# Exponentiating a block's product adjacency by one ScalarE instruction of 3328 elements, in place of four of 832 in four turns, in a graph attention kernel

## The chip, the cores and the metric

One Trainium2 chip; the kernel runs on all 8 of its cores, each with its own part of the output rows. The time is that of the slowest core, in microseconds (us) of the device. The engines are written as in the profile: PE (TensorE, PEld its weight loads), DVE (VectorE), ACT (ScalarE), POOL (GpSimd) and SP (SyncE, which issues the DMAs). Cores 0 to 3 are one die, 4 to 7 the other.

## The reference

Two layers over a graph of 3327 nodes with 128 features and a weighted adjacency `adj`. The first is a normalised aggregation; the second, in which nearly all of the time goes, is an attention of 128 heads over feature vectors of length 8:

```
h = relu(layernorm(x))
q = (h @ Wq.T).reshape(d, n, 8);  k, v likewise        # d = 128 heads, n = 3327
a = einsum('dnm,dmh' ...)                              # q k^T * scale, per head
a = softmax(a + adj + adj, axis=2)
out = einsum('dnm,dmh->dnh', a, v)
x = x + out.reshape(n, 8 * 128) @ Wo.T
```

The adjacency enters each score twice, and it is the same for all heads. So exp(score + 2 adj) can be made as exp of a sum, or as the product exp(score) * exp(2 adj), where the second factor is computed once and used by every head.

## The kernel before

Each core attends with 16 heads (`OWN`) over all queries, and with a small remainder. Queries are cut into 8 blocks (`BLOCKS`) of 416 (`NB`). The work is a sequence of 129 turns (`turns`): in each block one turn for each of the 16 heads, and in the first block one narrow turn more (`EXTRA` wide). A turn has 13 steps (`S`); a step takes two chunks of 128 keys against the block's queries, so its tile is 128 x 832 (2 x 416).

Nine steps of a turn are sums ("s" in `KINDS = "ssspssspssspp"`) and four are products ("p"):

- A sum step: PE makes the scores (L853), DVE adds them to twice the adjacency (L919, into `at_sum`), and ACT exponentiates three steps at once (L961, 128 x 2496).
- A product step: PE makes the scores (L853), ACT exponentiates them out of PSUM (L956, into `at_single`, 128 x 832), and POOL multiplies them by the exponentiated adjacency (L832).

PE then multiplies all of it with the values (L876). The order on ACT is fixed by `plan.exp_order`, in which a product stands ahead of the sum unit that surrounds it; in a turn ACT does product of step 3, sums 0 to 2, product of step 7, sums 4 to 6, products of steps 11 and 12, sums 8 to 10. The order on PE is written out by hand: scores run 10 steps ahead of the values (`SCORE_LEAD`). There are three score tiles in PSUM (`SCORES = 3`), so the scores of step n wait until those of step n - 3 are read: by DVE (`added`) if that was a sum, by ACT (`exped`) if it was a product. All engines work through their lists in order.

The adjacency of a block lies in one of two tiles, `adj[b % 2]` (in the profile `all_adj` and `heads_adj`), 26 chunks of 416. The last 8 chunks belong to the products. They are loaded in the first turns of the block before, and ACT must have exponentiated them, in place, by the time POOL comes to the block's first product (it waits for `adj_exped` at four per block). In the kernel before, `exp_adjacency(b + 1, i)` (L935) does this in four instructions of two chunks each (128 x 832). For the first block they lie ahead of the attention (L521), for the second in the narrow turn, where ACT has short instructions. For the third to the eighth block they stand in four turns near the end of the block before, one a turn (its last turn has none), between the exponentials of the product steps 11 and 12. The turn numbers below count from 0: block 1 is turns 17 to 32, and the four instructions for block 2 lie in turns 28 to 31.

Of the kernel before, what the change touches and what calls it, by code (L numbers as in the profile page):

```python
# [23 lines left out]
ACT = mybir.ActivationFunctionType  # L24
# [11 lines left out]
C = -(-N // P)  # L36
# [23 lines left out]
S = C // PAIR  # L60
# [226 lines left out]
PRODUCT_LOADS, SUM_LOADS = 16 * KINDS.count("p"), 16 * KINDS.count("s")  # L287
# [408 lines left out]
def attend(nc, adj_t, wo, qp_d, kp_d, v_d, o_d, keep):  # L696

    with ExitStack() as ctx:
        s = Scope(nc, ctx, "at")
        plan = Steps()  # L700
        adj = keep["adj"]
        product_loaded, sum_loaded = keep["product_adj_loaded"], keep["sum_adj_loaded"]
# [7 lines left out]
        adj_exped = keep["adj_exped"]  # L710
# [31 lines left out]
        first_product_chunk = PAIR * (S - plan.products)  # L742

        def slot(n):
            product, i, place = plan.slot[n]
            return (singles if product else sums)[i][:, place, :, 0:turns[n // S][2]]

        def adjacency(n):
            b, _, w = turns[n // S]
            pair = plan.pair[n % S]  # L750
            return adj[b % 2][:, PAIR * pair:PAIR * (pair + 1), 0:w]

        def scores_of(n):
            return score[n % SCORES][:, :, 0:turns[n // S][2]]
# [172 lines left out]
        @block.scalar  # L927
        def _(act):
            def exp_adjacency(b, i):

                if i == 0:
                    act.wait_ge(product_loaded[b % 2], PRODUCT_LOADS * (b // 2 + 1))
                j0 = first_product_chunk + PAIR * i
                tile = adj[b % 2][:, j0:j0 + PAIR, :]
                act.activation(tile, tile, ACT.Exp, scale=2.0).then_inc(adj_exped, 1)  # L935

            narrow_units, units_of_turn = 0, len(plan.units) // len(turns)
            for u in plan.exp_order:
                steps = plan.units[u]
                n = steps[0]  # L940
                t = n // S
                b, w = turns[t][0], turns[t][2]
                early = t + 1 + plan.products - plan.first_turn[b + 1] if 0 < b < BLOCKS - 1 else -1
                if early >= 0 and early < plan.products and n % S == S - 1:
                    exp_adjacency(b + 1, early)
                if w == EXTRA:

                    narrow_units += 1
                    if narrow_units > units_of_turn - plan.products:
                        exp_adjacency(b + 1, narrow_units - 1 - units_of_turn + plan.products)  # L950
                product, i, _ = plan.slot[n]
                if product:
                    act.wait_ge(scored, n + 1)
                    if plan.tenant[n] is not None:
                        act.wait_ge(used, plan.used(plan.tenant[n]))
                    act.activation(slot(n), scores_of(n), ACT.Exp).then_inc(exped, 1)  # L956
                else:
                    act.wait_ge(added, plan.of_kind(steps[-1], False))
                    tile = sums[i][:, 0:len(steps), :, 0:w]
                    tile = tile.rearrange("p s c n -> p (s c) n")  # L960
                    act.activation(tile, tile, ACT.Exp).then_inc(exped, 1)  # L961
# [376 lines left out]
```

## Time and profile before

| | |
|---|---|
| median of 3 runs | 1406.22 us (1405.83 to 1407.28) |
| the profiled execution | 1416.51 us |
| its span, slowest core (core 6) | 1414.7 us |
| its spans over the cores | 1399.1 to 1414.7 us |
| busy shares on core 6 | PE 96%, ACT 93%, DVE 90%, POOL 74% |
| the attention's share | from about 119 us to 1385 us of the span |

The span runs from the first to the last instruction of a core. Start times count from its beginning. A busy share is the union of an engine's instructions; PE's ends are modelled, and instructions that follow each other on ACT overlap by about 0.1 us, so that the distance from start to start, not the duration, says what an instruction costs its engine. PEclk is the clock that was granted to TensorE, as a share of 2.4 GHz.

### The profile page before, as it was taken

The page shows a single profiled execution, that of the slowest core. Times are in us where ns is not written, and L with a number is a line of the kernel's source. Part 1 is how long each engine was busy: PE and PEld are TensorE (multiplying, and loading weights), DVE is VectorE, ACT ScalarE, POOL GpSimd, SP SyncE. Part 2 cuts the span into 40 slices and gives each one's busy share as a digit, 9 for nine tenths or more (in the row PEclk, how much of TensorE's full clock was granted, in tenths as well). Part 3 has the DMA queues.
Part 4 walks back from the last instruction along what each step waited for, and adds up shares of the span by engine and source line. Part 5 has one row for each costly group of instructions (what it writes and reads, how often), then busy time and mean ns, then how long its engine had stood idle before and what let it go on. Part 6 is the DMA issues. An engine that isn't in the chain of part 4 may idle for free. (4 is left out here: it accounts for less than half of the span.)

```text
span 1414.7 us, 49066 instructions; the slowest of 8 cores (1399.1 to 1414.7 us)
## 1 busy us (share of the span) xinstructions
PE 1353.8 (96%) x21041; PEld 803.1 (57%) x21041; DVE 1278.8 (90%) x1454; ACT 1311.3 (93%) x1040; POOL 1053.8 (74%) x549
## 2 busy tenths in 40 slices
PE   6897999999999999999999999999999999999997
PEld 2443566556655665566655665565556655555555
DVE  6868999899999999999999999999989999999894
ACT  5177999999999999999999999999999999999992
POOL 0034788878877887788878888788878887798883
PEclk9998999999999999999999999999999999999889
DMA  9887444444442544434543444345433454345671
GB/s 288 268 212 180 128 111 123 107 105 113 120 128 69 131 122 111 106 97 122 132 102 94 122 112 129 86 109 131 116 104 97 113 130 115 88 102 104 134 129 23
DMA packets 106867, 173.80 MB, mean 123 GB/s; under 512 B 34133, under 2 KB 80525, under 8 KB 105877
## 3 DMA queue, kind: packets, MB, share of 16 engines
q1 hardware_dynamic: 97429, 166.15, 45.1%
q0 software_dynamic: 9216, 4.44, 2.6%
q8 instruction: 170, 2.79, 0.9%
q14 instruction: 52, 0.43, 0.1%
HBM read 155.08 MB, written 15.47 MB: 121 GB/s over the span
## 5 line engine op out<-in xcount | busy, mean ns | idle before, releaser
L961 ACT ACTIVATE at_sum<-at_sum 128x2496 f32<-128x2496 f32 (+1 forms) x387 | 883.5, 2283 | 0.3 <-DVE at_sum L919 0.3
L853 PE MATMUL at_score<-heads_q,heads_k 128*32 128x416 bf16 (+1 forms) x13416 | 808.5, 344 | 14.8 <-ACT at_single L956 6.7
L853 PEld LDWEIGHTS at_score<-heads_q,heads_k 128*32 128x32 bf16 x13416 | 536.0, 142 | 424.1 <-issue 258.9
L876 PE MATMUL at_acc<-at_sum,heads_v 128*9 128x416 f32 (+1 forms) x4644 | 687.8, 516 | 11.8 <-ACT at_sum L961 9.6
L832 POOL TENSOR_TENSOR at_single<-at_single,all_adj 128x832 f32<-128x832 f32 (+1 forms) x260 | 506.9, 1970 | 132.9 <-ACT at_single L956 132.9
L919 DVE SCALAR_TENSOR_TENSOR at_sum<-all_adj,at_score 128x832 f32<-128x832 f32 (+1 forms) x585 | 558.5, 1008 | 40.8 <-PE at_score L853 34.0
L832 POOL TENSOR_TENSOR at_single<-at_single,heads_adj 128x832 f32<-128x832 f32 x256 | 511.0, 2028 | 111.3 <-ACT at_single L956 111.2
L919 DVE SCALAR_TENSOR_TENSOR at_sum<-heads_adj,at_score 128x832 f32<-128x832 f32 x576 | 557.0, 1017 | 40.8 <-PE at_score L853 34.0
L956 ACT ACTIVATE at_single<-at_score 128x832 f32<-128x832 f32 x516 | 433.4, 861 | 13.8 <-PE at_score L853 13.6
L876 PE MATMUL at_acc<-at_single,heads_v 128*9 128x416 f32 (+2 forms) x2580 | 412.8, 446 | 0.0
L876 PEld LDWEIGHTS at_acc<-at_sum,heads_v 128*9 128x9 f32 x4644 | 161.9, 91 | 77.8 <-ACT at_sum L961 49.5
L876 PEld LDWEIGHTS at_acc<-at_single,heads_v 128*9 128x9 f32 x2580 | 113.7, 92 | 27.0 <-issue 1.5
L906 DVE COPY at_o<-at_acc 128x416 f32<-128x416 f32 (+1 forms) x126 | 73.2, 581 | 0.0
L475 PE MATMUL pr_psum<-pr_w,pr_h_t 128*128 128x512 f32 (+5 forms) x96 | 42.3, 602 | 4.9 <-DMA pr_w<-w 2.0
L446 POOL MEMSET all_joined_rows<- 128x128 f32 x4 | 1.0, 373 | 55.8 <-POOLq L121 55.8
L211 PE MATMUL ag_acc<-ag_a_in,all_adj 128*128 128x443 f32 x52 | 25.6, 575 | 14.3 <-DMA heads_adj<-a_out 14.3
L451 POOL TENSOR_TENSOR heads_adj<-pr_restq,heads_adj 128x1024 bf16<-128x1024 f32 (+2 forms) x4 | 8.5, 2131 | 35.0 <-ACT heads_adj L526 35.0
L475 PEld LDWEIGHTS pr_psum<-pr_w,pr_h_t 128*128 128x128 f32 (+2 forms) x96 | 17.5, 187 | 28.6 <-issue 24.3
L211 PEld LDWEIGHTS ag_acc<-ag_a_in,all_adj 128*128 128x128 f32 x52 | 10.2, 202 | 25.4 <-DMA heads_adj<-a_out 16.5
L211 PE MATMUL ag_acc<-heads_adj,all_adj 128*128 128x443 f32 x48 | 23.2, 567 | 0.0
L229 ACT ACTIVATE all_adj<-all_joined_rows,ag_stats 128x128 f32<-128x128 f32 x26 | 8.2, 389 | 9.9 <-DVE ag_stats L255 9.9
L211 PEld LDWEIGHTS ag_acc<-heads_adj,all_adj 128*128 128x128 f32 x48 | 9.7, 201 | 9.7 <-issue 9.7
(123 smaller groups left out, 268.6 us busy)
## 6 DMA issues: line engine op xcount, KB each, us to landing
heads_k<-k_parts_scratch SPq DMA_DIRECT2D x129, 468.0 KB
all_adj<-adj_t SPq DMA_DIRECT2D x52, 416.0 KB, 6.0
heads_adj<-adj_t SPq DMA_DIRECT2D x52, 416.0 KB, 5.9
heads_v<-v_scratch SPq DMA_DIRECT2D x129, 117.0 KB
heads_q<-q_parts_scratch SPq DMA_DIRECT2D x128, 58.5 KB
attended_scratch<-at_o SPq DMA_DIRECT2D x448, 14.6 KB
all_joined_rows<-attended_scratch POOLq DMA_DIRECT2D x6, 576.0 KB, 8.1
pr_w<-w SPq DMA_DIRECT2D x6, 512.0 KB, 8.7
```

The costliest lines, as they stand in the source:

```text
L211: last = pe.matmul(acc[side][:, 0:LOCAL], h[:, j, :], a_of(side, j, j + 1)[:, 0, :], start=(j == 0), stop=(j == C - 1))
L229: last = act.activation(h[:, j, :], x_sb[:, j, :], ACT.Identity, bias=stats[:, 0, j:j + 1])
L446: pool.memset(value[c][:, :, H:VW], 1.0).then_inc(ones_set, 1)
L451: pool.tensor_tensor(part(kind, c, 2), by_head(rest[kind], n), part(kind, c, 1), ALU.subtract).then_inc(part3[kind], 1)
L475: last = pe.matmul(to, tokens, weights, start=(side == 0), stop=(side == 1))
L832: pool.tensor_tensor(slot(n), slot(n), adjacency(n), ALU.mult).then_inc(multiplied, 1)
L853: last = pe.matmul(score[n % SCORES][row:row + STRIP, parity, 0:w], keys[:, PAIR * plan.pair[step] + parity, row:row + STRIP], q[t % KQV][ ...
L876: last = pe.matmul(acc[t % 2][row:row + VW, a:a + w // cuts], v[t % KQV][:, PAIR * plan.pair[n % S] + parity, :], slot(n)[:, parity, a:a + ...
L906: dve.tensor_copy(o[t % 2][:, 0:w], acc[t % 2][:, 0:w]).then_inc(kept, 1)
L919: dve.scalar_tensor_tensor(out=slot(n), in0=adjacency(n), scalar=2.0, in1=scores_of(n), op0=ALU.mult, op1=ALU.add).then_inc(added, 1)
L956: act.activation(slot(n), scores_of(n), ACT.Exp).then_inc(exped, 1)
L961: act.activation(tile, tile, ACT.Exp).then_inc(exped, 1)
```

## The change

From the third block on, the four instructions of 832 elements become one of 3328, over the same 8 chunks, in place. It stands where the last of the four stood: between the products of steps 11 and 12, in the last turn but one of the block before (turns 31, 47, 63, 79, 95 and 111). It raises `adj_exped` by four, so POOL's waits stay. The second block keeps its four instructions in the narrow turn, the first its own. The work per element is the same.

```
+            def exp_all_adjacency(b):
+                act.wait_ge(product_loaded[b % 2], PRODUCT_LOADS * (b // 2 + 1))
+                tile = adj[b % 2][:, first_product_chunk:C, :]
+                act.activation(tile, tile, ACT.Exp, scale=2.0).then_inc(adj_exped, plan.products)
...
                 early = t + 1 + plan.products - plan.first_turn[b + 1] if 0 < b < BLOCKS - 1 else -1
-                if early >= 0 and early < plan.products and n % S == S - 1:
-                    exp_adjacency(b + 1, early)
+                if early == plan.products - 1 and n % S == S - 1:
+                    exp_all_adjacency(b + 1)
```

On ACT, in turn 28, an instruction falls out (the same in turns 29 and 30). Before, with the numbers of the buffers:

```order
L961 ACTIVATE at_sum1<-at_sum1 128x2496 [waits at_added]
L956 ACTIVATE at_single0<-at_score0 128x832 [waits at_used,at_scored]
L935 ACTIVATE all_adj0<-all_adj0 128x832 [waits heads_product_adj_loaded0]
L956 ACTIVATE at_single1<-at_score1 128x832 [waits at_used,at_scored]
L961 ACTIVATE at_sum2<-at_sum2 128x2496 [waits at_added]
```

After (the lines are six numbers further on):

```order
L967 ACTIVATE at_sum1<-at_sum1 128x2496 [waits at_added]
L962 ACTIVATE at_single0<-at_score0 128x832 [waits at_used,at_scored]
L962 ACTIVATE at_single1<-at_score1 128x832 [waits at_used,at_scored]
L967 ACTIVATE at_sum2<-at_sum2 128x2496 [waits at_added]
L962 ACTIVATE at_single2<-at_score2 128x832 [waits at_used,at_scored]
```

Products 11 and 12 now follow each other. On ACT in turn 31, before:

```order
L956 ACTIVATE at_single0<-at_score0 128x832 [waits at_used,at_scored]
L935 ACTIVATE all_adj0<-all_adj0 128x832
L956 ACTIVATE at_single1<-at_score1 128x832 [waits at_used,at_scored]
L961 ACTIVATE at_sum3<-at_sum3 128x2496 [waits at_added]
L956 ACTIVATE at_single2<-at_score2 128x832 [waits at_used,at_scored]
```

and after:

```order
L962 ACTIVATE at_single0<-at_score0 128x832 [waits at_used,at_scored]
L941 ACTIVATE all_adj0<-all_adj0 128x3328 [waits heads_product_adj_loaded0]
L962 ACTIVATE at_single1<-at_score1 128x832 [waits at_used,at_scored]
L967 ACTIVATE at_sum3<-at_sum3 128x2496 [waits at_added]
L962 ACTIVATE at_single2<-at_score2 128x832 [waits at_used,at_scored]
```

The long instruction stands ahead of product 12, which reads `at_score1`. PE's own order isn't changed. At this place it reads so in the kernel before, where the second `at_exped` wait is that for product 12, since the scores of the next turn's step 2 need its score tile:

```order
L853 MATMUL at_score0<-heads_q2,heads_k2 32x416 [waits at_exped]
L853 MATMUL at_score0<-heads_q2,heads_k2 32x416 x7
L853 MATMUL at_score1<-heads_q2,heads_k2 32x416 [waits at_exped]
L853 MATMUL at_score1<-heads_q2,heads_k2 32x416 x7
L876 MATMUL at_acc1<-at_single4,heads_v1 9x416 [waits at_exped,at_multiplied]
```

All that PE has behind that wait, value products too, is queued behind it.

## Rows read from the trace of the kernel before

**Rows 1.** Spans and mean granted clock of two cores.

```profile
core 0: 1399.1 us, clock 0.994
core 6: 1414.7 us, clock 0.983
```

**Rows 2.** One stretch, core 6: busy PE, PEld, DVE, ACT, POOL; PEclk, DMA share, GB/s.

```profile
1000.00:1100.00 100.00, 97.52 (x1632) 57.79 (x1628) 93.33 (x102) 100.00 (x77) 79.58 (x42) 1.00 0.40 104
```

**Rows 3.** ACT's groups by form, core 6: busy, mean ns | idle before.

```profile
L961 ACT ACTIVATE at_sum<-at_sum 128x2496 f32<-128x2496 f32 x384 | 881.2, 2295 | 0.3 <-DVE at_sum L919 0.3
L956 ACT ACTIVATE at_single<-at_score 128x832 f32<-128x832 f32 x512 | 431.9, 865 | 12.6 <-PE at_score L853 12.4
L935 ACT ACTIVATE heads_adj<-heads_adj 128x832 f32<-128x832 f32 x16 | 14.3, 897 | 0.0
```

**Rows 4.** ACT over time, core 6: start, length, instruction.

```profile
419.16 0.85 ACT L956 ACTIVATE at_single<-at_score 128x832 f32<-128x832 f32 x1
...
429.49 0.85 ACT L956 ACTIVATE at_single<-at_score 128x832 f32<-128x832 f32 x1
...
439.82 1.61 ACT L956 ACTIVATE at_single<-at_score 128x832 f32<-128x832 f32 x2
441.31 2.30 ACT L961 ACTIVATE at_sum<-at_sum 128x2496 f32<-128x2496 f32 x1
443.49 0.87 ACT L956 ACTIVATE at_single<-at_score 128x832 f32<-128x832 f32 x1
...
449.37 1.61 ACT L956 ACTIVATE at_single<-at_score 128x832 f32<-128x832 f32 x2
```

**Rows 5.** All engines around turn 31's L935, core 6; idle and releaser in brackets.

```profile
430.23 0.90 ACT L935 ACTIVATE all_adj<-all_adj 128x832 f32<-128x832 f32 x1
431.03 0.86 ACT L956 ACTIVATE at_single<-at_score 128x832 f32<-128x832 f32 x1
431.94 0.59 PE L853 MATMUL at_score<-heads_q,heads_k 128*32 128x416 bf16 x8 [0.25 <-ACT at_single L956]
434.21 0.89 PE L876 MATMUL at_acc<-at_sum,heads_v 128*9 128x416 f32 x8 [0.28 <-ACT at_sum L961]
```

**Rows 6.** POOL over time, core 6, first product with block 2's adjacency.

```profile
444.64 2.00 POOL L832 TENSOR_TENSOR at_single<-at_single,all_adj 128x832 f32<-128x832 f32 x1
```

**Rows 7.** Core 4: PE's wait in the first layer, then two stretches by engine.

```profile
29.59 1.78 PE L211 MATMUL ag_acc<-ag_a_in,all_adj 128*128 128x443 f32 x2 [2.24 <-DMA heads_adj<-a_out]
...
29.70:33.10 3.40, 3.40 (x5) 1.67 (x6) 3.10 (x5) 1.74 (x5) 0.00 (x0) 0.50 0.98 318
33.20:36.60 3.40, 3.40 (x11) 1.71 (x10) 3.06 (x6) 1.07 (x5) 0.00 (x0) 1.00 0.97 330
```

**Rows 8.** Core 2: the same wait, and the stretch behind it.

```profile
20.16 1.01 PE L211 MATMUL ag_acc<-ag_a_in,all_adj 128*128 128x443 f32 x2 [2.33 <-DMA heads_adj<-a_out]
...
21.50:24.70 3.20, 3.20 (x6) 1.55 (x5) 3.03 (x4) 1.87 (x7) 0.00 (x0) 0.50 1.04 339
```

**Rows 9.** Core 1: the same wait, and the stretch behind it.

```profile
21.16 1.01 PE L211 MATMUL ag_acc<-ag_a_in,all_adj 128*128 128x443 f32 x2 [2.27 <-DMA heads_adj<-a_out]
...
21.20:24.50 3.30, 3.30 (x9) 1.77 (x10) 2.24 (x4) 1.20 (x5) 0.00 (x0) 1.00 0.98 301
```

**Rows 10.** Core 0: a longer and a shorter wait of PE, with the stretches behind.

```profile
63.70 0.33 PE L481 MATMUL pr_psum<-all_ident,pr_h 128*128 128x128 f32 x1 [2.96 <-DVE pr_h L594]
...
64.00:67.30 3.30, 2.92 (x5) 1.36 (x5) 3.09 (x12) 0.00 (x0) 0.00 (x0) 0.50 1.05 320
...
1368.19 0.89 PE L876 MATMUL at_acc<-at_sum,heads_v 128*9 128x416 f32 x8 [2.00 <-ACT at_sum L961]
...
1369.60:1373.00 3.40, 2.42 (x35) 1.57 (x28) 1.52 (x5) 0.42 (x1) 0.00 (x0) 1.00 0.02 5
```

**Rows 11.** Core 6: turn 122, at a lower clock, and turn 121.

```profile
1311.20:1322.40 11.20, 11.20 (x168) 6.17 (x164) 9.62 (x11) 9.98 (x9) 8.92 (x5) 0.81 0.34 85
1301.70:1311.20 9.50, 9.46 (x168) 5.84 (x159) 9.17 (x11) 9.50 (x8) 8.75 (x6) 0.98 0.74 118
```

## The prediction

> **What bounds the kernel now.** I first read the spans of the cores [rows 1], to know which core ends last and at what clock: core 6, at 1414.7 us, while core 0 with nearly the full clock ends at 1399.1 us. The median of the runs shown is 1406.22 us and the profiled execution took 1416.51 us; the sums below are differences, made on the profiled one, and carried over to the median. Then I read the busy times of a stretch of the attention [rows 2]. ACT is busy for all of its 100 us, PE for 97.5, DVE for 93.3, POOL for 79.6. The groups of ACT by form [rows 3] say the same of the whole: 0.3 us of idle time ahead of all 384 sum units, and 12.6 us ahead of 512 products. ACT's list is the bound, and PE is close behind it.
>
> ACT over time [rows 4] gives the prices. From one product of step 11 to the next a turn with an L935 takes 429.49 - 419.16 = 10.33 us, a turn without one 449.37 - 439.82 = 9.55 us. So each of the small instructions costs ACT, and with it the kernel, 0.78 us, though it lasts 0.897 us [rows 3]: neighbours overlap by 0.12 us. The reader is to see there that nothing hides it, and so that time saved on ACT should come off the end, six times over.
>
> How close PE is, a turn under a lower clock shows [rows 11]. At 0.81 of the clock PE is busy all of the 11.20 us and ACT only 9.98: PE is the bound there. 11.20 x 0.81 = 9.07 us is what PE needs for a turn at full clock, against the 9.55 us that ACT gives it. It has 0.48 us to spare in a turn.
>
> **Part one, what ACT saves.** Each of the six blocks loses four instructions of 0.78 us, 3.12 us, and gets one of 3328 elements. The trace has none of that length. A sum unit of 2496 elements costs 443.49 - 441.31 = 2.18 us from start to start [rows 4], so an element costs (2.18 - 0.78) / 1664 = 0.84 ns, and the long one 0.78 + 2496 x 0.84 ns = 2.88 us. By durations [rows 3] it is 0.897 + 2.097 = 2.99 us, less 0.12 of overlap, the same. The saving is 3.12 - 2.88 = 0.24 us; with the 0.80 us from start to start that one L935 shows [rows 5] it is 3.20 - 2.87 = 0.33 us. If nothing of the fixed part were saved it would be nothing. I take 0.25 us, six times: 1.5 us. Bounds: 0 and 2.0 us.
>
> **Part two, what it makes wait.** On ACT product 12 is queued behind the long instruction. Behind product 12 PE waits with the scores of step 2 of the next turn, and in order behind these with all its other work. Before, this wait was 0.25 us [rows 5]: PE was ahead and was stopped until product 12 was done. Now ACT comes to product 12 by 2.88 - 0.78 = 2.10 us later, and PE can't use that time, since its place in its list is the same. PE stands still for 0.25 + 2.10 = 2.35 us, in six places of each core. DVE has two steps to do meanwhile and then stands too; POOL finishes product 11.
>
> Does ACT pay for this standstill? From the end of product 12 on, every engine is where it was before in its list, or further. PE stands at the same scores, DVE has nothing left over, POOL has multiplied product 11 earlier relative to it. ACT has the sum unit of steps 8 to 10 before it, long ready, of 2.18 us, and PE makes the scores for ACT's following product meanwhile. So at full clock it costs ACT nothing: in turns 28 to 31 as they are, PE is stopped at the same place and ACT goes on without a gap. If that cover is gone, the bound is the whole 2.10 us each time. In the three turns that lose their L935, products 11 and 12 follow each other as they do at 439.82, a row that stands for most turns [rows 4]. POOL's first product with the new adjacency starts at 444.64 [rows 6]. The long instruction starts where the last small one did, 430.23 [rows 5], and so ends at 433.1, with over 11 us to spare; the DMAs of the loads don't move.
>
> **Part three, the clock.** PE's waits in this trace can be put beside the clock that follows them. A wait of 2.24 us on core 4 is followed by 3.4 us at 0.50, which is the 1.2 GHz level, and then the full 2.4 GHz again [rows 7]. One of 2.33 us on core 2 is followed by 0.50 too [rows 8]; one of 2.27 us on core 1 isn't [rows 9]. A wait of 2.96 us is followed by 0.50; one of 2.00 us at the end of the attention isn't [rows 10], and that one stands for six, on cores 0 to 5, of 2.00 to 2.09 us. The new standstill of 2.35 us lies just where both were seen: two of three near it fell. Against it, PE is busier around the new waits than in the first layer. I take that half of the six on a core are followed by a stretch of 3.4 us at 1.2 GHz.
>
> In such a stretch PE does 1.7 us less work. What it can make up is its own waiting: 0.28 us at the end of the sum unit just behind [rows 5], or at most the 0.48 us of a turn [rows 11]. The rest arrives at ACT, which has lost it for good, as it has no slack to win back. That is between 1.7 - 0.48 = 1.2 and 1.7 - 0.28 = 1.4 us; with none made up, 1.7. I take 1.3 us. Three times it is 3.9 us.
>
> **Sum.** -1.5 + 3.9 = +2.4 us: 1418.9 us for an execution like the profiled one, 1408.6 us for the median. So the predicted time is slightly above that of before, inside what a measurement of this kernel tells from no change, 0.2% or 2.8 us. With two drops a core it is +1.1, with four +3.7 us, which counts as slower; and the core that ends last is rather one with many.
>
> **Rivals.**
> - No drop of the clock. For it: six waits of 2.00 to 2.09 us and one of 2.27 us without one. Against it: 2.24 and 2.33 us with one. Then only the saving is left, 1406.2 - 1.5 = 1404.7 us, inside 0.2%; only with the larger bound and luck is it faster by more. The Trainium skill, "TensorE: Matmul & The Clock Gate", section "Why this matters for your kernels", names idle gaps between bursts of matmuls as what costs the clock, from a length on that is above this standstill's; by that rule this rival holds. Rows 7 and 8 show shorter waits that were followed by the low level, so the trace doesn't bear the rule out as a safe side.
> - Every standstill drops the clock. The mechanism is the same; it decides this way if 2.35 us is enough wherever it falls. 6 x 1.3 - 1.5 = +6.3 us, 1412.5 us. For it speaks only that its wait is longer than the two that fell; against it core 1.
> - PE doesn't come back in time though the clock stays: ACT runs dry behind product 12. This decides if the scores for the next product aren't made within the 2.18 us of the sum unit. At worst the 2.10 us are paid in full, 6 x 2.10 - 1.5 = +11.1 us, 1417.3 us. Against it: the same wait of PE in four turns of every block, with ACT busy for all of [rows 2].
> - It saves nothing, because the fixed part isn't saved, and the clock holds: 1406.2 us.
>
> **Chances.** Two to four drops a core 0.50, of it 0.20 slower by over 0.2% and 0.30 within. No drop 0.30, of it 0.27 within and 0.03 faster. Every one drops 0.10, slower. ACT runs dry 0.05, slower. No saving and no drop 0.05, within. Together: faster 0.03, same 0.62, slower 0.35. The range reaches from the no-drop case with a larger saving, 1404.0 us, to the case of six drops, 1412.5 us; left out are the dry ACT, and the far ends of both others.
>
> **What the changed profile would show.** Right: six L941 instructions of about 2.99 us; 9.55 us from product 11 to product 11 in turns 28 to 30 and 9.55 + 2.88 = 12.43 us in turn 31; PE idle for about 2.35 us ahead of the scores at product 12's end; behind some of them, not all, a stretch of 3.4 us at 0.50, with gaps on ACT ahead of products that add up to about 1.3 us. Wrong: a granted clock of 1.00 through all of the attention on core 0 (then the time is near 1404.7 us); gaps on ACT where the clock is full; or drops much longer than 3.4 us, each of which would cost twice as much.

## The result: 0.35% slower, and the profile after

| | before | changed |
|---|---|---|
| median | 1406.03 us (1405.25 to 1407.28, 8 runs) | 1410.65 us (1409.96 to 1414.84, 8 runs) |
| profiled execution | 1416.51 us | 1409.96 us |
| slowest core's span in it | 1414.7 us | 1408.0 us |

The ratio is 1.0035, with a 95% interval from 1.0026 to 1.0044: slower by 4.9 us (the medians lie 4.6 us apart), clearly more than the 0.2% that can be told from no change. All ratios and medians here and below leave out the executions in the slow state, in which a die ran at a lower clock and took some per cent longer. The two profiled executions can't be set against each other as a whole. That of before lost time on cores 6 and 7 in stretches at 0.81 late in the attention [rows 1, 11], which the changed kernel's happened not to have.

The spans and clocks of four cores of the changed kernel, beside [rows 1]:

```profile
core 0: 1406.4 us, clock 0.986
core 2: 1404.6 us, clock 0.985
core 5: 1408.0 us, clock 0.985
core 7: 1402.7 us, clock 0.987
```

Core 0 ended at 1399.1 us before. Its mean clock is now lower, 0.986 against 0.994.

ACT's groups by form on core 5, the slowest (busy, mean ns | idle before), answer to [rows 3]:

```profile
L967 ACT ACTIVATE at_sum<-at_sum 128x2496 f32<-128x2496 f32 x384 | 881.4, 2295 | 0.3 <-DVE at_sum L919 0.3
L962 ACT ACTIVATE at_single<-at_score 128x832 f32<-128x832 f32 x512 | 429.1, 865 | 8.4 <-PE at_score L853 8.2
L941 ACT ACTIVATE all_adj<-all_adj 128x3328 f32<-128x3328 f32 x3 | 8.9, 2983 | 0.0
L941 ACT ACTIVATE heads_adj<-heads_adj 128x3328 f32<-128x3328 f32 x3 | 8.9, 2980 | 0.0
L935 ACT ACTIVATE heads_adj<-heads_adj 128x832 f32<-128x832 f32 x4 | 3.6, 895 | 0.0
```

The long instruction, now there six times, lasts 2.98 us, where 2.99 was worked out. The small ones of the narrow turn are left.

ACT over time on core 0, in turn 31 and behind it (start, length), answers to [rows 4]:

```profile
423.08 2.98 ACT L941 ACTIVATE all_adj<-all_adj 128x3328 f32<-128x3328 f32 x1
425.95 0.86 ACT L962 ACTIVATE at_single<-at_score 128x832 f32<-128x832 f32 x1
426.69 2.30 ACT L967 ACTIVATE at_sum<-at_sum 128x2496 f32<-128x2496 f32 x1
428.87 0.87 ACT L962 ACTIVATE at_single<-at_score 128x832 f32<-128x832 f32 x1
```

From start to start the long one costs 425.95 - 423.08 = 2.87 us. Behind it ACT goes on without a gap: the sum unit takes its 2.18 us. This is the one standstill of core 0 in which the clock held. The next one, a block later, reads:

```profile
582.30 2.30 ACT L967 ACTIVATE at_sum<-at_sum 128x2496 f32<-128x2496 f32 x1
585.53 0.86 ACT L962 ACTIVATE at_single<-at_score 128x832 f32<-128x832 f32 x1 [0.94 <-PE at_score L853]
586.29 2.29 ACT L967 ACTIVATE at_sum<-at_sum 128x2496 f32<-128x2496 f32 x1
588.63 0.86 ACT L962 ACTIVATE at_single<-at_score 128x832 f32<-128x832 f32 x1
```

The same sum unit, and behind it ACT is dry for 0.94 us, waiting for PE's scores. From start to start this sum unit takes 585.53 - 582.30 = 3.23 us in place of 2.18, and the next one 588.63 - 586.29 = 2.34 us. Together ACT loses 1.05 + 0.16 = 1.21 us behind this standstill. The two stretches behind these standstills, by engine (PE, PEld, DVE, ACT, POOL, then PEclk), show the difference:

```profile
427.00:430.30 3.30, 3.01 (x52) 1.62 (x56) 2.04 (x2) 3.30 (x3) 2.36 (x2) 1.00 0.03 7
582.60:585.90 3.30, 3.30 (x32) 1.19 (x36) 1.02 (x1) 2.37 (x2) 1.87 (x1) 0.50 0.02 4
```

PE does 52 matmuls in the first and 32 in the second, at half the clock. All engines at such a place on core 5, the end of the standstill and what comes out of it, answer to [rows 5]:

```profile
427.06 0.92 PE L853 MATMUL at_score<-heads_q,heads_k 128*32 128x416 bf16 x8 [2.33 <-ACT at_single L962]
427.08 1.97 POOL L832 TENSOR_TENSOR at_single<-at_single,heads_adj 128x832 f32<-128x832 f32 x1 [1.65 <-ACT at_single L962]
...
428.03 1.02 DVE L919 SCALAR_TENSOR_TENSOR at_sum<-heads_adj,at_score 128x832 f32<-128x832 f32 x1 [2.24 <-PE at_score L853]
...
430.11 0.86 ACT L962 ACTIVATE at_single<-at_score 128x832 f32<-128x832 f32 x1 [0.93 <-PE at_score L853]
```

PE's wait is 2.33 us, where it was 0.25. It is the same length, to 0.01 us, in all 48 places (six on each of eight cores). These lines show the chain: ACT's long instruction holds up product 12, PE stands for 2.33 us, its clock falls for 3.4 us, and then ACT itself has nothing to do for 0.93 us. Behind 40 of the 48 standstills the granted clock fell to 0.50, the 1.2 GHz level, each time for 3.4 us: six on core 5, four on core 2, five on each other core.

### The profile page after: what moved, and what is told of

Same layout as the page of the kernel before. It is cut to its first block and busy times, and to the rows that moved or that the text cites. A ratio compares the mean times of both kernels' runs of the same rounds, so it can differ in the third digit from the quotient of the medians.

```text
span 1408.0 us, 49054 instructions; the slowest of 8 cores (1402.7 to 1408.0 us)
## 1 busy us (share of the span) xinstructions
PE 1348.0 (96%) x21041; PEld 803.0 (57%) x21041; DVE 1275.6 (91%) x1454; ACT 1308.2 (93%) x1022; POOL 1052.6 (75%) x549
```

## The experiments

All are told by the state of the granted clock on all cores, and by one stretch of ACT that every kernel has: from the first product exponential of turn 19 to that of turn 115. It holds all six blocks' instructions in question, and neither the first layer nor the late stretches at 0.81. Each ratio is to the kernel before on the same chip. In the kernel before it lasts 1234.27 - 298.87 = 935.40 us on core 0, and 935.3 to 935.7 us over the cores.

| kernel | standstill of PE | drops to 0.50, of 48 | stretch by core, us | ratio to before (95%) |
|---|---|---|---|---|
| before | 0.25 | 0 | 935.3 to 935.7 | |
| the change | 2.33 | 40 | 938.6 (4 drops), 939.9 to 940.1 (5), 941.2 (6) | 1.0035 (1.0026 to 1.0044) |
| change, measured again | 2.33 | 39 | 938.7 to 942.2 | 1.0030 (1.0019 to 1.0042) |
| filled, 9 groups | 0.75 left | 0 | 933.7 to 934.2 | 0.9983 (0.9956 to 1.0010) |
| filled, measured again | 0.75 left | 0 | 933.7 to 934.3 | 0.9989 (0.9980 to 0.9999) |
| filled, 2 groups | 1.97 to 2.10 left | 31 | 936.6 (2 drops) to 942.6 (6) | one execution |
| four at once | 2.60 | 40 | 940.2 to 942.7 | 1.0041 (1.0015 to 1.0068) |
| three and one | 1.64 | 0 | 934.3 to 935.3 | 0.9995 (0.9986 to 1.0004) |
| pairs (a dozen in place of six) | 0.94 to 0.95 | 0 of 96 | 934.2 to 935.1 | 0.9985 (0.9957 to 1.0012) |
| shifted | 2.33 | 15 | 935.0 (1 drop) to 937.6 (3) | 1.0003 (0.9977 to 1.0029) |

In two rows some of the stretches also hold pieces at 0.81, of 4.5 to 5.3 us, which lengthen them: cores 4 and 5 of the change measured again (942.2 is one of them), and cores 4 to 7 of the kernel with 2 groups (942.6 is one of them).

**Filling the standstill.** Theory A says that the clock's fall costs the time, theory B that the standstill does. So leave the standstill of all useful work as it is, and only let the array do something in it (the cut shows the edit to the changed kernel; `step == PAIR` is step 2, and the condition on `t + 1` picks the last turn of a block, whose scores these are):

```
+            def keep_warm(t):
+                pe.wait_ge(kept, t - 1)
+                keys = k_all[t % KQV][:].rearrange("r (p j) -> r j p", j=C)
+                for i in range(9):
+                    for row in range(0, P, STRIP):
+                        pe.matmul(acc[t % 2][row:row + STRIP, 0:NB], keys[:, i, row:row + STRIP], q[t % KQV][:, 0:NB],
+                                  start=True, stop=True, skip_group_check=True, tile_position=(0, row))
...
+                if step == PAIR and t + 1 in plan.first_turn[2:]:
+                    keep_warm(t)
```

> The changed kernel, with one edit: in its six standstills PE has 36 matmuls more, of the shape of the score matmuls, ahead of the scores that wait for product 12. They write to the accumulator tile of the turn to come, which its first values overwrite; the result isn't touched. Nine groups of four at 0.175 us are some 1.6 us of work inside a standstill of 2.33 us, so that what is left of idle time is about 0.8 us. Theory A, the clock: no stretch at 0.50 in the attention, ACT saves its 0.25 us six times, and the time is 1.5 us below that of before, ratio 0.999. Theory B, the standstill itself costs (PE's useful work and DVE's stand still as before): the time stays that of the change, ratio 1.0035, with the clock at 1.00 or not.

Measured: 0.9983, with a wide interval (0.9956 to 1.0010), and no drop on any core. All engines at the place on core 0:

```profile
425.98 2.99 ACT L952 ACTIVATE all_adj<-all_adj 128x3328 f32<-128x3328 f32 x1
...
428.29 0.73 PE L844 MATMUL at_acc<-heads_q,heads_k 128*32 128x416 bf16 x12
428.86 0.87 ACT L973 ACTIVATE at_single<-at_score 128x832 f32<-128x832 f32 x1
429.60 2.31 ACT L978 ACTIVATE at_sum<-at_sum 128x2496 f32<-128x2496 f32 x1
429.78 0.58 PE L864 MATMUL at_score<-heads_q,heads_k 128*32 128x416 bf16 x8 [0.76 <-ACT at_single L973]
...
430.41 1.02 DVE L930 SCALAR_TENSOR_TENSOR at_sum<-heads_adj,at_score 128x832 f32<-128x832 f32 x1 [1.91 <-PE at_score L864]
```

The scores still wait for product 12: they start 429.78 - 428.86 = 0.92 us after it, as in the change (426.87 - 425.95). DVE still waits for the scores, for 1.91 us. Yet the stretch is 1.7 us shorter than before. Theory B falls. Measured again beside the change on one chip:

> The change with nine groups of filling matmuls in each standstill, as in the first of these runs, now on the same chip as the change. Theory A: no drop, 0.999 of the kernel before, and so some 0.9955 of the change. Theory B (standing still costs by itself): no less than the change.

It took 1405.51 us (median), the change there 1411.13 us (its own expectation and ratio follow), the kernel before 1407.30 us, with a ratio of 0.9989 (0.9980 to 0.9999). So this version clearly beats the change. Against the kernel before its gain is 0.1%, which is at the edge of what can be told.

> The change itself once more, beside the next three on one chip, since the first comparison's intervals were wide. Theory A: four to six drops of 3.4 us a core at 0.50, and a ratio of 1.0035 to the kernel before.

Measured: 1.0030 (1.0019 to 1.0042), 39 drops: as the first time.

**Four small ones at once.** Is it the long instruction? Here it isn't there; the four small ones stand in its place:

```
-                if early == plan.products - 1 and n % S == S - 1:
-                    exp_all_adjacency(b + 1)
+                if early == plan.products - 1 and n % S == S - 1:
+                    for i in range(plan.products):
+                        exp_adjacency(b + 1, i)
```

> The small instructions are kept, but all four stand one behind the other where the long one stands. ACT's work is that of before to the last instruction (4 x 0.78 us a block). PE's standstill becomes 0.25 + 3 x 0.78 = 2.6 us. Theory A, the clock: every standstill on every core is followed by 3.4 us at 0.50, each costs 1.3 us, six of them 7.6 us, ratio 1.0054. Theory B, something in the long instruction itself costs: without it the time is that of before, ratio 1.000.

Measured: 1.0041 (1.0015 to 1.0068), where theory A had 1.0054 with a drop behind every standstill. ACT and PE on core 0, and the stretch behind:

```profile
419.64 3.26 ACT L935 ACTIVATE all_adj<-all_adj 128x832 f32<-128x832 f32 x4
422.79 0.86 ACT L963 ACTIVATE at_single<-at_score 128x832 f32<-128x832 f32 x1
...
426.33 0.86 ACT L963 ACTIVATE at_single<-at_score 128x832 f32<-128x832 f32 x1 [0.51 <-PE at_score L853]
```

```profile
423.70 0.58 PE L853 MATMUL at_score<-heads_q,heads_k 128*32 128x416 bf16 x8 [2.61 <-ACT at_single L963]
```

```profile
424.30:427.60 3.30, 3.30 (x32) 1.19 (x28) 1.59 (x2) 2.79 (x3) 1.73 (x2) 0.50 0.02 5
```

With exactly the instructions of the kernel before, only put together, the clock falls and the time is lost. It is not the long instruction. But not every standstill of 2.60 us was followed by a drop, as theory A had it: 40 of 48, four to six a core.

**Shorter standstills.** Two pairs in two turns, and three and one. `exp_chunks(b, i, many)` is one instruction over `many` of the four parts of two chunks each, from part `i` on:

```
-                if early == plan.products - 1 and n % S == S - 1:
-                    exp_all_adjacency(b + 1)
+                if early in (1, 3) and n % S == S - 1:
+                    exp_chunks(b + 1, early - 1, 2)
```

> Two instructions of 1664 elements in two turns, where the second and the fourth of the small ones stood. Each costs ACT 0.78 + 832 x 0.84 ns = 1.48 us, the two 2.96 us against 3.12; PE's standstill is 0.25 + 0.70 = 0.95 us, twelve times. Theory A, the clock: no drop (waits of 2.00 to 2.09 us had none), ACT saves 0.16 us six times, 1.0 us, ratio 0.9993. Theory B, standing still costs by its length: 12 x 0.70 us of new standstill are two thirds of the 6 x 2.10 us of the change, so some two thirds of its loss, ratio 1.002 or more.

```
+                if early == 2 and n % S == S - 1:
+                    exp_chunks(b + 1, 0, 3)
+                if early == 3 and n % S == S - 1:
+                    exp_chunks(b + 1, 3, 1)
```

> Three of the four chunks' pairs in one instruction of 2496 elements, the fourth alone in the next turn. ACT pays 2.18 + 0.78 = 2.96 us a block against 3.12; the longer standstill of PE is 0.25 + 1.40 = 1.65 us. Theory A: no wait under 2.0 us was followed by the low level, so no drop and 1.0 us less than before, ratio 0.9993. Theory B, the cost goes by the length of the standstill: 1.40 of the change's 2.10 us of new standstill, two thirds of its loss, ratio 1.002.

Measured: 0.9985 (0.9957 to 1.0012) and 0.9995 (0.9986 to 1.0004), no drop in either, and stretches that are 1.1 us shorter than before (median of the cores), where 1.0 was expected. PE on core 0 of the second:

```profile
417.39 0.58 PE L853 MATMUL at_score<-heads_q,heads_k 128*32 128x416 bf16 x8 [1.64 <-ACT at_single L966]
```

Standstills of 1.64 us cost nothing that can be seen; theory B had wanted two thirds of the loss.

**Fewer fillers.** `range(9)` in `keep_warm` becomes `range(2)`.

> The change with only two filling groups, 0.35 us, in each standstill of 2.33 us, so that some 2.0 us of idle time are left. Seven waits of 2.00 to 2.09 us in the kernel before had no drop behind them. If the length of the wait decides alone: no drop at all. If where it falls decides too, some drop, fewer than the 40 of 48 of the change. One look, the granted clock is what is read.

31 of 48 dropped the clock. Four of the 48 waits, three of them with a drop, were longer than planned, 2.05 to 2.10 us; all others were 1.97 to 1.99 us. PE on core 7, where all six dropped it, and the stretch behind:

```profile
424.63 0.58 PE L864 MATMUL at_score<-heads_q,heads_k 128*32 128x416 bf16 x8 [1.98 <-ACT at_single L973]
```

```profile
425.60:428.90 3.30, 3.30 (x32) 1.14 (x28) 1.71 (x2) 3.08 (x3) 2.03 (x2) 0.50 0.00 0
```

So waits that were no longer than those without a drop in the kernel before [rows 10] do drop the clock, often. From this length on the length alone doesn't decide; at 1.64 us and below there was no drop at all.

**Shifted.** If where a standstill falls decides too, then breaking up their even distances must change the count. In every other block the long instruction comes two turns earlier:

```
-                if early == plan.products - 1 and n % S == S - 1:
+                if early == plan.products - 1 - 2 * (b % 2) and n % S == S - 1:
                     exp_all_adjacency(b + 1)
```

> The long instruction, in every other block two turns (19.1 us) earlier than in the change. Number and length of the standstills are the same, 2.33 us six times a core, but their distances are alternately 138 and 176 us in place of 157. Theory A1, any standstill of 2.33 us drops the clock: six drops a core and a time not below that of the change, ratio 1.0035 to 1.0045. Theory A2, whether one drops hangs on when it comes: in the change the low stretches of a core begin 157.0 us apart and the standstills 156.9, so that after the first that dropped all others did; broken up, about half of them drop, three a core, and the time is 1.5 - 3.9 = 2.4 us above that of before, ratio 1.0017.

Measured: 15 of 48, one to three a core, where three a core were expected, and a ratio of 1.0003 (0.9977 to 1.0029). Four stretches behind standstills of 2.33 us on core 0, the first, second, third and fourth:

```profile
405.90:409.20 3.30, 3.30 (x32) 1.35 (x36) 1.02 (x1) 2.37 (x2) 1.96 (x1) 0.50 0.16 57
582.00:585.30 3.30, 3.02 (x52) 1.65 (x56) 2.04 (x2) 3.30 (x3) 2.36 (x2) 1.00 0.00 2
718.60:721.90 3.30, 3.01 (x52) 1.64 (x56) 2.04 (x2) 3.30 (x3) 2.36 (x2) 1.00 0.12 43
894.10:897.40 3.30, 3.30 (x32) 1.24 (x28) 1.82 (x2) 2.98 (x3) 1.91 (x2) 0.50 0.00 0
```

The same six standstills of the same length on each core, at other distances, drop the clock 15 times and not 40. It isn't the new place in the block that spares them: the second, fourth and sixth of a core weren't moved, and these dropped the clock 23 of 24 times in the change and 7 of 24 times here. In the change, low stretches on core 0 begin at 582.5, 739.5, 896.6, 1053.6 and 1210.6 us, 157.0 apart, and its long instructions are 578.69 - 423.08 = 155.6 us apart where no drop lies between them, and 156.9 where one does:

```profile
578.69 2.98 ACT L941 ACTIVATE heads_adj<-heads_adj 128x3328 f32<-128x3328 f32 x1
...
735.55 2.97 ACT L941 ACTIVATE all_adj<-all_adj 128x3328 f32<-128x3328 f32 x1
```

Where a standstill ends against these low stretches separates those that dropped the clock from those that didn't. PE on core 0, behind its first and second standstill:

```profile
426.87 0.58 PE L853 MATMUL at_score<-heads_q,heads_k 128*32 128x416 bf16 x8 [2.33 <-ACT at_single L962]
582.47 0.57 PE L853 MATMUL at_score<-heads_q,heads_k 128*32 128x416 bf16 x4 [2.33 <-ACT at_single L962]
```

and on core 2, behind its fifth and sixth:

```profile
1051.85 0.41 PE L853 MATMUL at_score<-heads_q,heads_k 128*32 128x416 bf16 x4 [2.33 <-ACT at_single L962]
1208.70 0.41 PE L853 MATMUL at_score<-heads_q,heads_k 128*32 128x416 bf16 x4 [2.33 <-ACT at_single L962]
```

Core 0's second ended at 582.47, right where its low stretch began (582.53). Its first ended at 426.87, 1.35 us behind 582.53 - 157.01 = 425.52, the same place one distance earlier, and had no drop. Core 2's fifth ended 1.36 us before its last low stretch began (1053.21); its sixth ended 1.52 us before 1053.21 + 157.01 = 1210.22, and had none.

Counted like this on all cores of the change, the 40 that dropped the clock ended between 1.36 us before and 0.09 us behind the start of their low stretch. The other eight ended outside: core 2's last 1.52 us before, and the first of seven cores 0.55 to 1.40 us behind. In the change measured again the 39 lie between 1.37 us before and 0.10 us behind, and the other nine outside too.

This gives the repetition. Where a core's first standstill ends too late, the next comes 155.6 us behind it, so 1.4 us earlier against 157.0, and drops the clock. The delay by the drop makes the next distance 156.9 us, so that it comes only 0.1 to 0.2 us earlier and drops it again, until it has slipped out, as core 2's last did. The distances and places are measured, and the shift bears the account out; no run set the distance to other values one by one, and why there is such a place every 157.0 us isn't shown.

## Why the prediction held, and the step that missed

The time lay in the stated range, and the main case, the clock, is the cause. One step was sized wrong, the number of drops. With it the likelier outcome, no difference that can be told (0.62), didn't come; slower had been given 0.35.

- **What ACT saves.** Forecast 0.25 us a block, 1.5 us in all; measured in the filled kernel, where no drop hides it, 935.5 - 933.8 = 1.7 us, 0.28 a block. The long instruction costs 2.87 us from start to start, and was put at 2.88.
- **The standstill.** Forecast 2.35 us, measured 2.33. That it costs nothing by itself was right: core 0's first, and all of the filled, the paired and the three-and-one kernels.
- **A drop's price.** Forecast 1.3 us. Fewest against most drops in the change: (941.16 - 938.61) / 2 = 1.27; over the cores with five, (940.0 - 933.8) / 5 = 1.24 us, and ACT's own rows behind one of them 1.21. The bounds of 1.2 and 1.4 held it.
- **How many drops.** This step missed: "half of the six on a core are followed by a stretch of 3.4 us at 1.2 GHz". It was five, four once and six once. The half came from two of three waits of nearly this length in the first layer, each looked at by itself; how the six of a core follow one another was left out. They hang together by their distance. In the shifted kernel, where the even distance is broken, it was about two of six. With five and six, -1.7 + 5 x 1.24 = +4.5 and -1.7 + 6 x 1.24 = +5.7 us, and the median went up by 4.6. The forecast of +2.4 us was too low for this reason; its own figure for four drops, +3.7 us, was the nearer.
- **The rivals.** No drop: fallen, though a kernel in which it holds by filling came out as that rival's 1404.7 us said, 0.9989 of before. The Trainium skill, "TensorE: Matmul & The Clock Gate", section "Why this matters for your kernels", warns of idle gaps that are longer than this standstill. Here gaps of 2.33, and even of 1.98 us, were followed by the low level, so the trace doesn't agree with it as a safe side, and the measurement decides. Every standstill drops: not even at 2.60 us. ACT runs dry at full clock: excluded by core 0's first standstill, behind which the product at 428.87 follows without a gap, and by the filled kernel. Nothing saved: excluded by the filled kernel's 1.7 us.

The six waits of 2.00 to 2.09 us at the end of the attention [rows 10] were taken as a sign for a safe length, and they are none: waits of 1.97 to 2.10 us dropped the clock in 31 of 48 places.

## What to carry to other kernels

Where ScalarE is the bound, merging its instructions saves little for each (0.28 us a block of four here), and what it gathers into one place is a standstill for TensorE behind it. Ask how long the array stands still at the longest, not how long it does on average. Here 1.64 us cost nothing, and at 1.97 to 2.60 us the clock fell in many places, for 1.24 us each time in the change. Keep such a standstill short by splitting the work (two and two), or fill it with matmuls into a tile that is overwritten anyway. Either saves 1 to 2 us of 1406 here against the kernel before, so the choice is mainly one of not losing more.

## What the runs showed of the hardware beyond that

Behind these standstills a fall of the clock to 1.2 GHz lasted 3.4 us each time, in all kernels that had one. Whether a standstill of 1.97 to 2.60 us brings one depends on when it comes: of standstills of 2.33 us, 40 of 48 did at one set of distances and 15 of 48 at another. So a delay that such a fall causes can set up the next, and a loss that looks like chance in one place becomes regular.
